# A graph-attention layer: a longer ring of gathered rows, and one addition of edge terms for keys and values

## The diff under test

The ring has 24 places, and a place is the tile's number modulo 24, computed by a multiplication and a shift instead of a mask. The landing semaphores are separate from the ring's length: 6. Keys get two buffers, which lie ahead of the 13 value buffers in one array with rows of 33 elements; a strided view names the key buffer and the value buffer of a group together. One VectorE instruction for each item adds the edge terms, broadcast over the two halves, to keys and values. It stands where the key additions stood.

```diff
-TR = 16
+LANDS = KNOWN + 1
+TR = 24
+TR_SHIFT = 16
+TR_FACTOR = -(-(1 << TR_SHIFT) // TR)
...
-                link(V.tensor_scalar(slot[:], tmin[:], TR - 1, None, ALU.bitwise_and))
-                V.tensor_copy(slotf[:], slot[:]).then_inc(fields, 1)
+                link(V.tensor_scalar(tmul[:], tmin[:], float(TR_FACTOR), None, ALU.mult))
+                link(V.tensor_scalar(turns[:], tmul[:], TR_SHIFT, None, ALU.arith_shift_right))
+                link(V.tensor_scalar(slot[:], turns[:], float(-TR), None, ALU.mult))
+                V.tensor_tensor(slotf[:], tmin[:], slot[:], ALU.add).then_inc(fields, 1)
...
-        val = sb("val", [P, VR, GI, H, CW])
+        sums = sb("sums", [P, 2 + VR, GI, H, CW])
+        keys, val = sums[:, 0:2, :, :, :], sums[:, 2:, :, :, :]
-        kq = sb("kq", [P, GI, D])
...
-                pool.wait_ge(tile_in[t % TR], 16 * (t // TR + 1))
+                pool.wait_ge(tile_in[t % LANDS], 16 * (t // LANDS + 1))
...
                     dve.wait_ge(e_ps, n + 1)
-                    wait(dve, alpha_done, n)
+                    wait(dve, alpha_done, n - 1)
+                    wait(dve, wv_last, n - VR + 1)
+                    wait(dve, wv_done, n - VR + 1)
                     dve.wait_ge(issued, need)
+                    k, v = n % 2, 2 + n % VR
                     for i in range(GI):
-                        last = V.tensor_tensor(kq[:, i, :], tkv[:, bass.ds(places[i], 1), 0:D].rearrange("e a c -> e (a c)"),
-                                               p_e[:, i * D:(i + 1) * D], ALU.add)
-                    last.then_inc(k_done, 1)
+                        last = V.tensor_tensor(sums[:, k:v + 1:v - k, i, :, 0:C],
+                                               tkv[:, bass.ds(places[i], 1), :].rearrange("e a (t h c) -> e (a t) h c", t=2, h=H),
+                                               p_e[:, i * D:(i + 1) * D].rearrange("e (h c) -> e h c", h=H).unsqueeze(1)
+                                               .broadcast_to([P, 2, H, C]), ALU.add)
+                    last.then_inc(v_done, 1)
 
                 late = 1 if starts_batch(n) else 0
                 add_item(n, 0 - late, blocks)
-                if here:
-                    wait(dve, wv_last, n - VR + 1)
-                    wait(dve, wv_done, n - VR + 1)
-                    for i in range(GI):
-                        last = V.tensor_tensor(val[:, n % VR, i, :, 0:C],
-                                               tkv[:, bass.ds(places[i], 1), D:2 * D].rearrange("e a (h c) -> e (a h) c", h=H),
-                                               p_e[:, i * D:(i + 1) * D].rearrange("e (h c) -> e h c", h=H), ALU.add)
-                    last.then_inc(v_done, 1)
...
-                    dve.wait_ge(k_done, n + 1)
-                    V.tensor_tensor(kq[:], kq[:], p_qd[:].rearrange("e (i c) -> e i c", i=GI), ALU.mult).then_inc(prod_done, 1)
+                    dve.wait_ge(v_done, n + 1)
+                    V.tensor_tensor(keys[:, n % 2, :, :, 0:C], keys[:, n % 2, :, :, 0:C],
+                                    p_qd[:].rearrange("e (i h c) -> e i h c", i=GI, h=H), ALU.mult).then_inc(prod_done, 1)
```

More of the change, by code:

```diff
@@ L146, in index_and_nodes @@
         tmin = sb("tmin", [P, NC], I32)
+        tmul = sb("tmul", [P, NC], I32)
+        turns = sb("turns", [P, NC], I32)
         slot = sb("slot", [P, NC], I32)
@@ L628, in edges @@
         p_ex = p_al[:, 256:256 + P]
-        tile_in = [sem(f"tile_in{i}") for i in range(TR)]
+        tile_in = [sem(f"tile_in{i}") for i in range(LANDS)]
         attr_in = [sem(f"attr_in{i}") for i in range(AR)]
@@ L637, in edges @@
         at_ps, at_sb, st_ps, st_sb, sq_done, onehot_done = (sem(n) for n in ("at_ps", "at_sb", "st_ps", "st_sb", "sq_done", "onehot_done"))
-        e_ps, q_ps, k_done, v_done, prod_done, alpha_done = (sem(n) for n in ("e_ps", "q_ps", "k_done", "v_done", "prod_done", "alpha_done"))
+        e_ps, q_ps, v_done, prod_done, alpha_done = (sem(n) for n in ("e_ps", "q_ps", "v_done", "prod_done", "alpha_done"))
         wv_done, wv_last, agg_ps, acc_done, scaled = (sem(n) for n in ("wv_done", "wv_last", "agg_ps", "acc_done", "scaled"))
@@ L759, in _ @@
                                     pattern=[[-BI, H]], channel_multiplier=1).then_inc(setup, 1)
-            nc.gpsimd.memset(val[:, :, :, :, C:CW], 1.0).then_inc(setup, 1)
+            nc.gpsimd.memset(sums[:, :, :, :, C:CW], 1.0).then_inc(setup, 1)
             def landed(t):
-                pool.wait_ge(tile_in[t % TR], 16 * (t // TR + 1))
+                pool.wait_ge(tile_in[t % LANDS], 16 * (t // LANDS + 1))
             for t in range(NTG):
@@ L779, in _ @@
                     out=tkv[:, t % TR, :], out_offset=None, in_=kv_dram,
-                    in_offset=bass.IndirectOffsetOnAxis(ap=sidx[:, j % SR, u:u + 1], axis=0), engine_sem=issued).then_inc(tile_in[t % TR], 16)
+                    in_offset=bass.IndirectOffsetOnAxis(ap=sidx[:, j % SR, u:u + 1], axis=0), engine_sem=issued).then_inc(tile_in[t % LANDS], 16)
             for t in range(NTG - KNOWN, NTG):
@@ L935, in step @@
                     V.tensor_reduce(alpha[:, j % 2, :, t0:t0 + GI].rearrange("e h i -> e i h"),
-                                    kq[:].rearrange("e i (h c) -> e i h c", h=H), axis=AX.X, op=ALU.add).then_inc(alpha_done, 1)
+                                    keys[:, n % 2, :, :, 0:C], axis=AX.X, op=ALU.add).then_inc(alpha_done, 1)
                 if late:
```

## The program it belongs to

```python
h = maximum(layernorm(x), 0)                       # 12500 x 128
q, k, v = h @ Wq + bq, h @ Wk + bk, h @ Wv + bv    # 4 heads of 32
e = edge_attr @ We                                 # 200000 x 128
kj = k[src] + e
vj = v[src] + e
alpha = einsum('ehc,ehc->eh', q[dst], kj) / sqrt(32)
alpha = softmax of alpha over the edges with the same dst
agg = segment_sum(vj * alpha[:, :, None], dst)
out = agg + (h @ Wskip + bskip)
y = gelu(gelu(out @ W1 + b1) @ W2 + b2)
return x + out + y
```

## The kernel as it stood

| | |
|---|---|
| median of 3 runs | 2436.64 us (2436.6 to 2445.38) |
| profiled execution, its own time | 2435.77 us |
| span in its trace | 2434.0 us |
| busy share of the span: PE, DVE, ACT, POOL | 77%, 85%, 68%, 65% |
| mean granted TensorE clock | 0.974 of full speed |

### Profiler output for the unedited kernel

How to read it: one execution, slowest core, us unless ns; L and a number is a source line. 1 busy time by engine, 2 the same in 40 slices (tenths; PEclk the granted TensorE clock), 3 DMA queues, 4 the chain that set the end, 5 groups by cost and what they waited for, 6 DMA issues and landing times. The chain is left out here.

```text
span 2434.0 us, 67546 instructions
## 1 busy us (share of the span) xinstructions
PE 1880.2 (77%) x14040; PEld 1582.9 (65%) x14040; DVE 2064.0 (85%) x7354; ACT 1648.3 (68%) x5236; POOL 1591.9 (65%) x1652
## 2 busy tenths in 40 slices
PE   6867777777777777777778777777777778777779
PEld 2346666766666666667667666676666667666654
DVE  7858888888888888888888888888888888888876
ACT  4546677767777777676776777677777676677736
POOL 4237777767767677677676676767766766667514
PEclk9989999999999999999999999999999999999979
DMA  8756444444444444444444444444444444444328
GB/s 221 236 168 182 120 111 116 114 108 113 117 110 114 110 115 114 108 114 113 109 113 111 111 118 105 116 110 113 113 110 113 112 112 111 114 109 114 86 76 244
DMA packets 406254, 299.52 MB, mean 123 GB/s; under 512 B 266444, under 2 KB 354374, under 8 KB 405744
## 3 DMA queue, kind: packets, MB, share of 16 engines
q0 software_dynamic: 76912, 211.15, 30.4%
q1 hardware_dynamic: 328960, 84.17, 15.6%
HBM read 265.21 MB, written 33.65 MB: 123 GB/s over the span
## 5 line engine op out<-in xcount | busy, mean ns | idle before, releaser
L778 POOL DMA_INDIRECT tkv<-kv_rows,sidx x1564 | 1512.7, 967 | 630.3 <-issue 460.4
L901 DVE TENSOR_TENSOR kq<-tkv,p_e 128x128 f32<-128x128 f32 x1664 | 367.1, 281 | 278.1 <-DMA tkv<-kv_rows,sidx 150.9
L1062 PE MATMUL p_e<-we,at 128*128 128x128 f32 x832 | 192.8, 314 | 473.5 <-DVE val L911 473.4
L965 ACT ACTIVATE onehot<-iota_f,ndl 128x128 f32<-128x128 f32 x1664 | 526.4, 389 | 9.3 <-DMA ndl<-item_nodes 9.2
L1076 PE MATMUL p_qd<-qt,st 128*128 x3328 | 494.5, 293 | 0.6
L1062 PEld LDWEIGHTS p_e<-we,at 128*128 128x128 f32 x832 | 124.8, 189 | 559.5 <-issue 474.2
L1099 PE MATMUL p_ag<-wv,onehot 128*128 128x132 f32 x3280 | 463.4, 283 | 21.3 <-DVE acc L804 13.8
L804 DVE TENSOR_TENSOR acc<-acc,p_ag 128x132 f32 x1640 | 458.2, 279 | 20.8 <-DVE acc L804 12.2
L1076 PEld LDWEIGHTS p_qd<-qt,st 128*128 128x128 f32 x3328 | 418.1, 197 | 38.1 <-issue 19.3
L1099 PEld LDWEIGHTS p_ag<-wv,onehot 128*128 128x128 f32 x3280 | 416.8, 195 | 33.7 <-DVE acc L804 24.6
L993 ACT ACTIVATE wv<-val,ex 128x33 f32<-128x33 f32 x1664 | 394.6, 313 | 9.6 <-issue 9.5
(11 more groups left out here) (167 smaller groups left out, 1426.7 us busy)
## 6 DMA issues: line engine op xcount, KB each, us to landing
tkv<-kv_rows,sidx POOLq DMA_INDIRECT x1564
araw<-in_edge_attr_dram SPq DMA_DIRECT2D x384, 64.0 KB
kv_rows<-nodes SPq DMA_DIRECT2D x13, 896.0 KB, 4.4
skip<-skip_rows SPq DMA_DIRECT2D x24, 256.0 KB, 4.1
x<-in_x_dram SPq DMA_DIRECT2D x24, 256.0 KB, 4.4
out_dram<-res SPq DMA_DIRECT2D x24, 256.0 KB, 3.2
skip_rows<-nodes SPq DMA_DIRECT2D x13, 448.0 KB, 5.6
xs<-in_x_dram SPq DMA_DIRECT2D x29, 128.0 KB, 3.7
```

What stands on the lines that cost most here:

```text
L778: nc.gpsimd.indirect_dma_start(out=tkv[:, t % TR, :], out_offset=None, in_=kv_dram, in_offset=bass.IndirectOffsetOnAxis(ap=sidx[:, j % SR, ...
L901: last = V.tensor_tensor(kq[:, i, :], tkv[:, bass.ds(places[i], 1), 0:D].rearrange("e a c -> e (a c)"), p_e[:, i * D:(i + 1) * D], ALU.add)
L965: last = S.activation(onehot[:, slot, i, :], iota_f[:], ACT.Square, bias=ndl[:, j % 2, t:t + 1])
L1062: T.matmul(p_e[:, 0:D], at[:], we4[:, 0, :], start=True, stop=True)
```

## Timing with the edit

About level: a run takes 0.37% less time than it did.

| | before | after |
|---|---|---|
| median | 2439.94 us (2436.6 to 2445.38, 7 runs) | 2429.81 us (2429.16 to 2431.98, 7 runs) |
| span of the profiled execution | 2434.0 us | 2428.0 us |
| VectorE busy, 600 to 1200 us | 522.46 us | 499.56 us |

The ratio is 0.9963, with a 95% interval from 0.9952 to 0.9973: 10 us faster, or 0.4%, where 150 us were forecast.

What follows compares the result with a forecast made beforehand. The prediction took the edge stage to become bound by GpSimd's issue, at 1.26 us a gather. Of GpSimd's 169.5 us of waits for VectorE about 150 would go: 2437 - 150 = 2287 us, range 2262 to 2350 us.

Steps and rivals of the forecast that it cites:

- its first: Edge stage, 600 to 1800 us: GpSimd and VectorE pace each other; VectorE idles 143.9 us before its additions.
- The 42.2 us: VectorE's idle time before L901 put down to its own reduction, 600 to 1800 us; the second key buffer removes it.
- The longer ring: Ring between GpSimd and VectorE: eight more places absorb the uneven groups.
- GpSimd's 169.5 us of waits for VectorE: GpSimd's waits for L911 over the whole stage: the most the change can bring, about 150 us of it expected.
- The merged addition: VectorE's edge-term additions: one of 256 elements saves some 0.09 us an item, 0.36 us a group.
- the two accumulations now back to back: VectorE's accumulations: standing back to back may give back a few tens of ns, with VectorE in slack.
- The strongest way to the other side: VectorE's strided, broadcast 256-element addition at half rate: 0.26 us more for each of 1664 items, near 2480 us; slower 0.03.
- 4.15: VectorE's work in us for a group of four items after the change, down from 4.50, below GpSimd's 4.75.
- GpSimd's 1.255 us a gather: GpSimd's gather issue in the edge stage: 1.26 us a gather without waits on the full ring, the limit after the change.

## Looking back

### Why the prediction was wrong

The time fell by 10 us and not by 150, and the step of the prediction that failed is its first: that VectorE idles ahead of its additions because it waits for gathered rows, its own reduction or the issue of a gather, so that GpSimd and VectorE pace each other through the ring. It took the names in the idle rows at their word.

**What set the step.** VectorE's own instruction stream. A step is what VectorE does for one group of four items. At its head the stream loads numbers from SBUF into registers (node blocks, ring places, a gather count) one after the other, and the first addition starts 1.61 to 1.62 us after the first load began in the kernel before, 1.71 in the changed one, with a longer stretch only in some 5 to 7% of the steps. VectorE has too little work queued to cover that: when the first load begins in the changed kernel, one to three of its instructions are still to start, and its last work ends 1.05 us later on average. So it idles 160.7 us in 1200 there, 0.69 us for each of 232 groups. With the loads of places and count moved to where four additions stand queued, the changed kernel took 2259.96 us, 170 less; with the count loaded once more it took 2698.89, 269 more. The Trainium skill says in "Perfetto Trace Analysis", section Sequencer Loop, that an engine's instructions are pushed into a queue while the sequencer itself starts control instructions when it reads them. By that rule a chain of register loads delays whatever stands behind it and the queue runs dry; the trace agrees: in one step of the changed kernel 1.71 us pass from the first load to the addition, and in 0.65 us of them the engine is idle.

**The idle rows.** They named gathered rows for 68.5 us before and 82.6 after. But the gathers were 8 to 10 tiles ahead of the group in the kernel before and 17 to 19 in the changed one, where 5 are waited for, and with the count loaded once more the row shows 140.3 us under that name while GpSimd stands still 263.1 us on a full ring. The 42.2 us that the second key buffer was to remove are of the same kind: in the steps that carry the reduction's name, too, the first addition started 1.62 us after the first load (median), and with that buffer 17.3 us still stand under this name. The views infer a releaser from semaphore events; when the engine is held up by its own register instructions, what they name is a semaphore that had moved before.

**The longer ring.** It was to absorb uneven groups. With the ring put back to 16 places the changed kernel took 2431.91 us, against 2429.81. GpSimd's 169.5 us of waits for VectorE were taken as the most that the change could win; they were slack of the engine that was not the limit, and 144.6 us of them are left after the change.

**The merged addition.** This term was close: 0.36 us a group was forecast. Additions of 128 elements start 0.20 us apart and those of 256 elements 0.33. From a group's first addition to the instruction behind its last, the four for the keys took 0.83 us on average and the four for the values 0.80; the four merged ones take 1.33. That is 0.30 us less, or about 120 us for 416 groups. With the two losses below taken out, the kernel took 2322.99 us, against 2437.36 for the kernel before in the same series of runs, 114 less. The head of its step is as it was before (1.64 us against 1.63), and the rest of the step is 0.28 us shorter: the saving is real and reaches the end.

**What took it back.** First, the two accumulations now back to back: the prediction gave them a few tens of ns, covered by slack. They cost 0.15 us in the mean step; with one put between the merged additions the changed kernel took 2368.92 us, 61 less. Second, a cost that the prediction did not see: the two waits for a free value buffer, which are one instruction in the stream, moved along from in front of the value additions, where four key additions were queued ahead of them, to the head of the step, where nothing hides them. The buffer had long been free, and the instruction still takes 0.10 us; with it moved away, the changed kernel took 2387.81 us, 42 less. So of the 0.30 us a group that the merged additions save, 0.15 and 0.10 were given back; 0.05 us for 416 groups would be some 20 us, and 10 were measured.

**The strongest way to the other side**, that the strided and broadcast addition runs at half rate, did not happen: 416 ns for 256 elements against 278 to 282 for 128 is 1.1 ns an element. Its price did not come out of its terms either: 4.15 + 4 x 0.26 = 5.19 us a group is hardly more than the 5.17 us of the kernel before, so 2480 us did not follow.

The figure itself was not out of reach: once the loads were hidden, GpSimd's 1.255 us a gather was the limit, as forecast for the change, and the time 2259.96 us. The change alone did not remove what stood ahead of it. How much of the 170 us the old kernel would gain from the moved loads alone was not run; so what the longer ring and the merged addition are worth beside them is open.

### What to carry to other kernels

Before an engine's idle time is put down to data, look at the register and wait instructions of its own stream around the gap: if the work starts the same time after a register load in nearly every step, the data was hardly what it waited for; a run with one load more, or with the loads moved, decides it. Read dynamic indices one step ahead, at a place where several long instructions are queued, and keep waits there too, even those that are always met. When two instructions are merged, check what stood between them: here an accumulation that waits for another lost its cover, and two waits theirs.

### What the runs showed of the hardware

In these traces a register load of VectorE from SBUF takes 0.34 us for four values and 0.32 for one, and the next load of the chain starts 0.37 to 0.39 us after its start; with a range check behind it one value costs 0.65 us of the stream, all of it on the path here (269 us for 416 groups). One instruction that waits for two semaphores long since reached took 0.10 us a step. VectorE's work meanwhile goes on from its queue: in the kernel with the loads moved, a load from 1200.63 to 1200.97 us and one from 1201.00 to 1201.32 ran beside the merged additions of 1200.34 to 1201.72. Independent additions of 128 elements, 278 to 282 ns each, start 0.20 us apart; an accumulation that waits for the end of the one ahead of it starts 0.43 us after that one's start.
